# A decoder layer on eight cores: every engine's list of calls in a new order

### What is the reference?

```python
x = layernorm(x + self_attn(x))          # 16 heads of 16, causal, ALiBi, biases
x = layernorm(x + cross_attn(x, ctx))    # 32 heads of 8, ctx of 128 channels, 2-axis rotary on q and k
x = layernorm(x + (silu(x @ wg.T) * (x @ wu.T)) @ wd.T)   # hidden 1024
```

### Which lines change?

Every list is put in a new order; no call is added, removed or altered, but for two bare waits in GpSimd's list (`pool.wait_ge(S.spread[1], ...)` and `pool.wait_ge(C.spread[1], ...)`), which go away. On SP, `load_ffn("wg")` and `load_late(1)` move ahead of the first `shift_row`, `load_ffn("wu")` behind it, and `load_angles()` behind that. On GpSimd the low parts of the weights are spread otherwise. On ScalarE the weight splits move, and `attn_high(S, 0, 0)` goes ahead of exponentials 2 and 3. On VectorE the moves are in the low parts of tile 1, the rotations, and the residual, statistics and norm steps around the cross attention. On PE, the second tile's `max_scores`, the projections of C, and `transpose_input` and `project(1, 0)` move, and the feed-forward's products change places with the last attention calls.

The diff, with what is left out marked by a line of dots:

```diff
@@ -449,11 +449,11 @@
         sp.dma_start(biases[:], a["biases"]).then_inc(s_const, 16)
         sp.dma_start(stream[:].rearrange("p t r e -> p (t r) e"), chunks(a["x_tok"], NT * NP)).then_inc(s_tok, 16)
         store_angles()
+        load_ffn("wg")
+        load_late(1)
+        shift_row(S, 0)
+        load_ffn("wu")
         load_angles()
-        shift_row(S, 0)
-        load_late(1)
-        load_ffn("wg")
-        load_ffn("wu")
         shift_row(S, 1)
...
         load_ffn_down(0)
@@ -530,57 +530,55 @@
             nc.gpsimd.tensor_tensor(h_parts[j][1], hid[n % 2].rearrange("p (h n) -> p h n", h=HPJ),
                                     h_parts[j][0].bitcast(F32), ALU.subtract).then_inc(f_hlo, 1)
 
+        zero_values(S, 0)
         nc.gpsimd.memset(minus_half[:], -0.5).then_inc(s_set, 1)
         pool.wait_ge(s_set, 1)
         nc.gpsimd.memset(ones[:], 1.0).then_inc(s_ones, 1)
-        zero_values(S, 0)
+        sw.split_low(pool, nc.gpsimd, "wo")
+        masks()
+        out_bias(S, 0)
+        cw.split_low(pool, nc.gpsimd, "wv")
+        out_bias(S, 1)
+        ctx_input(0)
         zero_values(S, 1)
-        masks()
-        ctx_input(0)
+        cw.split_low(pool, nc.gpsimd, "wq")
         ctx_input(1)
-        out_bias(S, 0)
-        out_bias(S, 1)
-        cw.split_low(pool, nc.gpsimd, "wv")
         cw.split_low(pool, nc.gpsimd, "wk")
-        sw.split_low(pool, nc.gpsimd, "wo")
+        fw.split_low(pool, nc.gpsimd, "wg", 0)
+        cw.split_low(pool, nc.gpsimd, "wo")
+        fw.split_low(pool, nc.gpsimd, "wg", 1)
+        by_cos(0)
+        inverse_deviation(S, 0, 0)
+        inverse_deviation(S, 0, 1)
+        by_cos(1)
         for done in (*S.qkproj, S.vproj):
             pool.wait_ge(done, NT)
         waits_alone(pool)
         pool.dma_start(K3[C][C.SPLIT:C.ROWS_X].bitcast(F16), a["x_k_rows"].to_broadcast([1, NT, NG * TOK]))\
             .then_inc(C.const_rows, 16)
-        pool.wait_ge(S.spread[1], NT * len(S.spreads(1)))
-        cw.split_low(pool, nc.gpsimd, "wq")
-        cw.split_low(pool, nc.gpsimd, "wo")
-        fw.split_low(pool, nc.gpsimd, "wg", 0)
-        fw.split_low(pool, nc.gpsimd, "wg", 1)
-        by_cos(0)
-        inverse_deviation(S, 0, 0)
         zero_values(C, 0)
-        inverse_deviation(S, 0, 1)
-        by_cos(1)
-        out_bias(C, 0)
         zero_values(C, 1)
         by_cos(2)
         inverse_deviation(S, 1, 0)
         inverse_deviation(S, 1, 1)
-        pool.wait_ge(C.spread[1], len(C.spreads(1)))
+        by_cos(3)
         fw.split_low(pool, nc.gpsimd, "wd0")
         fw.split_low(pool, nc.gpsimd, "wd1")
+        out_bias(C, 0)
         out_bias(C, 1)
...
 
@@ -705,89 +703,89 @@
         high(0, 0, 1)
         high(0, 1, 0)
         high(0, 1, 1)
+        cw.split_high(act, "wk")
+        cw.split_high(act, "wv")
+        sw.split_high(act, "wo")
         high(1, 0, 0)
         high(1, 0, 1)
         high(1, 1, 0)
         high(1, 1, 1)
+        third_copy(act, nc.scalar, S, 1, 1)
         place_v_self(0)
-        cw.split_high(act, "wk")
-        cw.split_high(act, "wv")
-        sw.split_high(act, "wo")
-        third_copy(act, nc.scalar, S, 1, 1)
         place_v_self(1)
+        cw.split_high(act, "wq")
         probs(S, 0, 0)
         probs(S, 0, 1)
-        cw.split_high(act, "wq")
+        fw.split_high(act, "wg", 0)
+        fw.split_high(act, "wg", 1)
+        cw.split_high(act, "wo")
+        attn_high(S, 0, 0)
         probs(S, 0, 2)
         probs(S, 0, 3)
-        cw.split_high(act, "wo")
-        fw.split_high(act, "wg", 0)
-        attn_high(S, 0, 0)
-        fw.split_high(act, "wg", 1)
         plain(0)
         attn_high(S, 0, 1)
-        plain(1)
-        fw.split_high(act, "wu", 0)
-        fw.split_high(act, "wu", 1)
         probs(S, 1, 0)
         probs(S, 1, 1)
         rot_high(0)
         probs(S, 1, 2)
         probs(S, 1, 3)
+        plain(1)
+        attn_high(S, 1, 0)
         input_high(S, 0)
+        fw.split_high(act, "wu", 0)
+        fw.split_high(act, "wu", 1)
+        rot_high(1)
+        attn_high(S, 1, 1)
+        plain(2)
         place_v(0)
-        rot_high(1)
-        plain(2)
-        attn_high(S, 1, 0)
-        place_v(1)
-        fw.split_high(act, "wd0")
-        attn_high(S, 1, 1)
         rot_high(2)
         rows_high(0)
+        input_high(S, 1)
         spread_q(C, 0)
-        input_high(S, 1)
-        fw.split_high(act, "wd1")
+        place_v(1)
         plain(3)
+        fw.split_high(act, "wd0")
         rot_high(3)
         rows_high(1)
         probs(C, 0, 0)
         probs(C, 0, 1)
         spread_q(C, 1)
         probs(C, 0, 2)
+        fw.split_high(act, "wd1")
         probs(C, 0, 3)
         probs(C, 0, 4)
         probs(C, 0, 5)
         probs(C, 0, 6)
+        attn_high(C, 0, 0)
         probs(C, 0, 7)
-        attn_high(C, 0, 0)
...
@@ -972,77 +970,77 @@
         low(0, 0, 0)
         low(0, 0, 1)
         third_copy(dve, nc.vector, S, 0, 0)
+        spread_q(S, 0)
+        third_copy(dve, nc.vector, S, 0, 1)
         low(0, 1, 0)
         low(0, 1, 1)
-        third_copy(dve, nc.vector, S, 0, 1)
-        spread_q(S, 0)
         low(1, 0, 0)
+        low(1, 0, 1)
         maxima(S, 0, 0)
         maxima(S, 0, 1)
         maxima(S, 0, 2)
         maxima(S, 0, 3)
+        third_copy(dve, nc.vector, S, 1, 0)
         shifts(S, 0)
-        low(1, 0, 1)
-        third_copy(dve, nc.vector, S, 1, 0)
         low(1, 1, 0)
+        spread_q(S, 1)
         low(1, 1, 1)
-        spread_q(S, 1)
         normalise(S, 0, 0)
         maxima(S, 1, 0)
         maxima(S, 1, 1)
         attn_low(S, 0, 0)
-        normalise(S, 0, 1)
         maxima(S, 1, 2)
         maxima(S, 1, 3)
+        normalise(S, 0, 1)
         add_residual(S, 0, 0)
         shifts(S, 1)
         statistics(S, 0, 0)
+        swapped(0)
         attn_low(S, 0, 1)
-        swapped(0)
+        by_sin(0)
+        rotated(0)
         add_residual(S, 0, 1)
         statistics(S, 0, 1)
         normed(S, 0, 0)
-        by_sin(0)
-        rotated(0)
+        rot_low(0)
         normed(S, 0, 1)
-        rot_low(0)
+        normalise(S, 1, 0)
         swapped(1)
         by_sin(1)
+        attn_low(S, 1, 0)
         input_low(S, 0)
         rotated(1)
-        normalise(S, 1, 0)
+        add_residual(S, 1, 0)
         normalise(S, 1, 1)
         rot_low(1)
-        attn_low(S, 1, 0)
+        statistics(S, 1, 0)
+        attn_low(S, 1, 1)
         swapped(2)
         by_sin(2)
-        add_residual(S, 1, 0)
+        add_residual(S, 1, 1)
         rotated(2)
-        statistics(S, 1, 0)
-        attn_low(S, 1, 1)
+        statistics(S, 1, 1)
+        normed(S, 1, 0)
         rot_low(2)
+        normed(S, 1, 1)
         rows_low(0)
         third_copy(dve, nc.vector, C, 0, 0)
+        input_low(S, 1)
         spread_q(C, 0)
-        add_residual(S, 1, 1)
-        statistics(S, 1, 1)
+        fw.split_low(dve, nc.vector, "wu", 0)
         maxima(C, 0, 0)
-        normed(S, 1, 0)
-        normed(S, 1, 1)
         maxima(C, 0, 1)
-        input_low(S, 1)
-        fw.split_low(dve, nc.vector, "wu", 0)
         maxima(C, 0, 2)
         maxima(C, 0, 3)
-        fw.split_low(dve, nc.vector, "wu", 1)
+        swapped(3)
         maxima(C, 0, 4)
         maxima(C, 0, 5)
+        by_sin(3)
         maxima(C, 0, 6)
         maxima(C, 0, 7)
-        swapped(3)
+        rotated(3)
         shifts(C, 0)
-        by_sin(3)
-        rotated(3)
+        fw.split_low(dve, nc.vector, "wu", 1)
         rot_low(3)
         rows_low(1)
...
@@ -1051,40 +1049,40 @@
         maxima(C, 1, 1)
         maxima(C, 1, 2)
         maxima(C, 1, 3)
+        normalise(C, 0, 0)
         maxima(C, 1, 4)
         maxima(C, 1, 5)
         maxima(C, 1, 6)
         maxima(C, 1, 7)
-        normalise(C, 0, 0)
+        attn_low(C, 0, 0)
...
         normalise(C, 1, 0)
+        input_low(C, 0)
         attn_low(C, 1, 0)
-        input_low(C, 0)
+        normalise(C, 1, 1)
         add_residual(C, 1, 0)
-        statistics(C, 1, 0)
         gated(0, 0)
-        normed(C, 1, 0)
         hidden(0, 0)
-        normalise(C, 1, 1)
+        attn_low(C, 1, 1)
         gated(0, 1)
         hidden(0, 1)
-        attn_low(C, 1, 1)
+        add_residual(C, 1, 1)
+        statistics(C, 1, 0)
+        statistics(C, 1, 1)
         gated(0, 2)
...
+        statistics(F, 0, 1)
+        normed(F, 0, 0)
+        last_hidden_low()
         normed(F, 0, 1)
-        last_hidden_low()
         add_residual(F, 1, 0)
+        add_residual(F, 1, 1)
         statistics(F, 1, 0)
-        add_residual(F, 1, 1)
         statistics(F, 1, 1)
...
@@ -1331,12 +1329,12 @@
         pe.wait_ge(s_bias, 16)
         pe.wait_ge(s_ones, 1)
         bias_first(0, 0)
+        project_raw(0, 0)
         bias_first(0, 1)
-        project_raw(0, 0)
         project_raw(0, 1)
         bias_first(1, 0)
+        project_raw(1, 0)
         bias_first(1, 1)
...
@@ -1350,43 +1348,43 @@
         scores(S, 0, 1)
         attend(S, 0, 0)
```

(59 more changed lines are left out.)

47 lines of the change are left out of this document (20 added, 27 removed).

### Where does the old version spend its time?

The page is one execution under the profiler, slowest core; times in us unless marked ns, Lnnn a source line. Parts: engine busy times, 40 slices in busy tenths (PEclk is TensorE's granted clock), DMA queues, the critical chain, the costliest instruction groups (busy, mean ns, idle before and its releaser), DMA issues.

```text
span 158.8 us, 3653 instructions; the slowest of 8 cores (154.5 to 158.8 us)
## 1 busy us (share of the span) xinstructions
PE 118.7 (75%) x1212; PEld 99.7 (63%) x1212; DVE 100.2 (63%) x203; ACT 69.6 (44%) x112; POOL 53.1 (33%) x62
## 2 busy tenths in 40 slices
PE   1999999884999545025932597768999999999940
PEld 1677765563896533024821585546899999999940
DVE  0319977975437887886996719655365563367552
ACT  2179697745257586603105943234613221523100
POOL 6136506166855731061960000011013340352311
PEclk9999999999569995555555569999999999999995
DMA  3995500795000536400000000000000000001002
GB/s 111 190 322 191 126 10 4 229 262 180 2 0 4 143 104 230 119 0 4 0 0 4 0 4 2 4 6 4 4 0 0 0 4 0 0 4 35 33 0 68
DMA packets 4449, 9.54 MB, mean 60 GB/s; under 512 B 1138, under 2 KB 2290, under 8 KB 4163
## 3 DMA queue, kind: packets, MB, share of 16 engines
q1 hardware_dynamic: 4208, 9.13, 19.8%
q10 hardware_dynamic: 191, 0.18, 0.6%
q0 software_dynamic: 32, 0.01, 0.0%
HBM read 8.18 MB, written 1.08 MB: 58 GB/s over the span
## 4 chain that ended last, share of the span: by engine, by line
PE 52%; DVE 17%; issue 12%; ACT 8%; DMA 6%; DVEq 1%; SPq 1%; POOLq 0%; POOL 0%; ACTq 0%
PE max_scores L1115 5%; DMA q<-in_f_wg 5%; PE max_scores L1116 4%; PE max_scores L1117 4%; PE chain L1115 4%; DVE maxima L856 4%; PE chain L1132 4%; PE chain L1116 4%; PE chain L1117 4%; ACT q_rows L618 3%; PE max_scores L1200 2%; PE pv L1249 2%; PE chain L1122 2%; DVE stream L897 2%; PE max_scores L1132 2%
## 5 line engine op out<-in xcount | busy, mean ns | idle before, releaser
L524 POOL TENSOR_TENSOR rstd<-rstd,minus_half 128x1 f32<-128x1 f32 x12 | 6.8, 564 | 57.8 <-DVE rstd L911 57.8
L648 ACT ACTIVATE probs<-scores 128x512 f32<-128x512 f32 x24 | 13.8, 593 | 9.8 <-PE scores L1230 9.2
L1249 PE MATMUL pv<-values,probs 128*64 128x64 f32 x384 | 16.1, 239 | 2.7 <-ACT probs L648 2.5
L856 DVE TENSOR_REDUCE maxima<-max_scores 128x8 f32<-128x512 f32 x23 | 15.1, 686 | 4.7 <-PE max_scores L1200 4.6
L1249 PEld LDWEIGHTS pv<-values,probs 128*64 128x64 f32 x384 | 14.6, 152 | 4.4 <-issue 3.8
L530 POOL TENSOR_TENSOR attn_w_then_hidden<-s_k,attn_w_then_hidden 128x512 fp32r<-128x512 f32 x7 | 9.0, 1288 | 15.3 <-ACT attn_w_then_hidden L689 15.3
L1200 PE MATMUL max_scores<-x_k,q 96*128 96x64 f16 x128 | 7.3, 217 | 6.4 <-DVE q L848 4.2
L1200 PEld LDWEIGHTS max_scores<-x_k,q 96*128 96x128 f16 x128 | 6.1, 114 | 7.9 <-issue 7.6
L689 ACT ACTIVATE attn_w_then_hidden<-s_k 128x512 fp32r<-128x512 f32 x8 | 5.0, 631 | 13.0 <-DVE s_k L944 13.0
L897 DVE TENSOR_TENSOR stream<-chain,stream 128x256 f32<-128x256 f32 x11 | 4.5, 420 | 8.1 <-PE chain L1117 8.1
L1230 PE MATMUL scores<-q,x_k 97*64 97x256 f16 x64 | 7.1, 322 | 3.2 <-DMA q<-maxima_t 2.8
(11 more groups left out here) (185 smaller groups left out, 370.4 us busy)
## 6 DMA issues: line engine op xcount, KB each, us to landing
probs<-in_late_w SPq DMA_DIRECT2D x2, 512.0 KB, 6.7
q<-in_f_wg SPq DMA_DIRECT2D x1, 1024.0 KB, 8.2
q<-in_f_wu SPq DMA_DIRECT2D x1, 1024.0 KB, 10.5
probs<-in_f_wd SPq DMA_DIRECT2D x2, 512.0 KB, 5.8
x_k<-in_x_T SPq DMA_DIRECT2D x2, 256.0 KB, 5.1
stream<-in_x_tok SPq DMA_DIRECT2D x1, 512.0 KB, 9.6
cos_sin<-cos_sin_table SPq DMA_DIRECT2D x1, 512.0 KB, 5.2
k_split_parts<-k SPq DMA_DIRECT2D x4, 128.0 KB
```

What stands on the lines that cost most here:

```text
L648: nc.scalar.activation(PT[pr][:, bass.ts(x, 512)], psX[k % 2][:], ACT.Exp).then_inc(L.exp, 1)
L856: nc.vector.tensor_reduce(mx[t][:, bass.ts(m, 8)], max_banks(L, t)[m % len(max_banks(L, t))][:].rearrange("p (c k) -> p c k", k=SEQ), AX_X ...
L1249: last = nc.tensor.matmul(psO[pr][(h % 2) * SEQ:(h % 2 + 1) * SEQ, col:col + VW], PT[pr][:, bass.ts(h, SEQ)], vb(L, t)[:, pr, h * L.VS:h * ...
```

### How fast was the old version?

| what | value |
|---|---|
| median of 3 runs | 161.73 us (160.83 to 162.13) |
| the profiled execution | 160.37 us |
| its span, slowest core (2) | 158.8 us; the cores 154.5 to 158.8 us |
| busy in the span | PE 75%, weight loads 63%, VectorE 63%, ScalarE 44%, GpSimd 33% |
| mean granted clock | 0.860 on core 2, 0.86 to 0.90 on the others |
| chain that ended last | PE 52%, DVE 17%, issue 12%, ACT 8%, DMA 6% |

### Faster or slower?

The kernel now needs 8.0% less time.

| kernel | median, us | lowest to highest, us | ratio to before, 95% interval |
|---|---|---|---|
| before | 161.59 | 160.83 to 162.13 | |
| changed | 149.97 | 148.24 to 159.18 | 0.920 [0.914, 0.926] |

The change saves 8% (7.4 to 8.6). Forecast were 148.9 us and 144 to 156. In this text medians take in every execution, and ratios only those that ran within 1.5% of the fastest of their kernel and had no half of the chip slowed at a lower clock (here without 159.18 and 150.77 us). The profiled one took 149.16 us around a span of 147.6, where before 160.37 stood around 158.8.

What follows compares the result with a forecast made beforehand. Bound: the half-idle middle of some 90 us, delaying tile 0's gate product. The ideal walk gains 15.5 us, less 2.7 for clock and meetings: 12.8, so 147.6 profiled, 148.9 with the median's 1.36 added; range 144 to 156.

Steps and rivals of the forecast that it cites:

- Start: PE's first calls to first maxima: reordering costs nothing, `ones` 0.2 us; masks ready at 20, first used at 21.94.
- First scores of tile 1: Self-attention: 46.95 to 41.2, 5.7 us earlier, of which 3.1 from `attn_high` starting sooner and 2.7 from PE's clock.
- Spread and `shifts(C, 0)`: Cross attention, tile 0: `spread_q(C, 0)` 4.5 us earlier at 60.8, `shifts(C, 0)` 11.3 us earlier at 71.8.
- First maximum of tile 1: Cross attention, VectorE: 79.4 for 94.78, 15.4 us earlier, as PE is through its calls when the spread ends.
- `shifts(C, 1)`: Cross attention, tile 1: 87.0 for 101.87, 14.9 us earlier; stage 7.6 us; `wd1` cover for exponential 6 thin, 1.4 us.
- Clock: First open price: PE's clock dropping at 38 to 47 or staying low after 79, 0 to 5.2 us, taken as 1.7.
- Meetings of GpSimd and VectorE: Second open price: VectorE steps stretched beside GpSimd's, nothing to 3.3 us, taken as 1.0; 0.5 by the skill's page.
- Gate product and tail: Feed-forward: gate product at 97.8 for 114.53, 16.7 us earlier; at the end 0.7 and 0.25 us given back.
- (a): Middle: a third to half of the lead lost to hand-overs between in-order engines, 4 to 8 us, 152.5 to 156.5; 0.17.
- (b): Cross attention, 79 to 98: clock stays low, 12 us more less 2.4 of holes, 158.5; sign PEclk 5; 0.08.
- (c): Feed-forward: clock falls, its 24 products take 2.5 us for 1.43, 27 us if all did, so slower; 0.04.
- (d) and (e): (d) VectorE bounds the middle, order does nothing, 161.7, 0.04; (e) both prices nil, 146.2, down to 143, 0.05.

Runs made afterwards that it cites:

- experiment 2: Changed kernel with PE's first bias calls back ahead of the projections and GpSimd's `ones` back ahead of the value zeroes: 146.72 us, ratio 0.911.
- Experiment 7: Kernel before with only SP's queue of loads in the new order, every other list old: 156.86 us, ratio 0.972.
- experiment 8: Kernel before with GpSimd's two low parts of `wd` moved behind `by_cos(3)`: 162.16 us, ratio 0.994.
- Experiment 6: Changed kernel with PE's start and `ones` old, and old order again behind the cross attention's first shifts: 149.31 us, ratio 0.923.
- experiment 9: Changed kernel with PE's start and `ones` old, plus 55 unread filler products in PE's idle places: 144.97 us, ratio 0.896.
- Experiments 10 and 11: Experiment 9's kernel plus five fills in the self-attention, the same kernel on two chips: 153.47 us (ratio 0.948), then 152.64 us (no ratio).
- experiments 1 and 2: First of them: changed kernel with only PE's two bias calls of keys back ahead of the projections, 147.48 us, ratio 0.915; for the other see experiment 2.
- experiment 4: Changed kernel, new start kept, plus 38 unread filler products where PE idles: 148.56 us, ratio 0.923.

### Why was the prediction right, and where it was not?

*Start: missed.* I wrote that PE was busy throughout, "so nothing", and gave `ones` 0.2 us. On four of eight cores the first maxima came 2.0 to 3.8 us later than before. That is the step that failed: I took it that a busy engine does the same calls in the same time in another order. In the old order the second bias product filled the wait for `wq`, and with the projection moved ahead of it core 5 stood 1.30 us. The larger part is the pace: core 5 ran at half pace until 16, and so did core 6 until 14.9, which did not wait for `wq`. What in the order costs the pace is open. `ones` alone: PE begins at 3.49 to 3.51 on every core, where it began at 2.6 to 3.6. With both undone the kernel is 0.9 points faster by the ratio, and 3.3 us by the medians (149.97 and 146.72). The masks were ready at 22.4 for my 20, as late as everything on that core and ahead of their use at 25.18; on core 2 of experiment 2 they were ready at 19.1 for a use at 20.50.

*First scores of tile 1: right in size, two causes.* 5.7 us predicted; from the first maxima on the stages took 10.1 and 9.4 for 9.8 and 9.5. Experiment 7 gives 4.1 of the slowest core's lead (47.3 to 43.2) to the queue of loads alone, clock of 38 to 47 included. I had not seen that the queue's worth is largest on the slowest core: in the medians S1 moves by 3.9 us with the old start (45.8 to 41.9, experiment 2), of which the queue alone gives 2.9.

*Spread and `shifts(C, 0)`: right.* The stage was walked at 11.0 and took 10.4. The bound by stretched steps is shown by experiment 8. Experiment 6 measured 149.31 for the 149.9 of the walk.

*First maximum of tile 1: right*, 3.3 for 2.9. *`shifts(C, 1)`: 9.9 for 7.6*, with waits of VectorE for PE of 1.19, 1.46, 0.46, 0.52 and 0.26 us between the maxima. Its cover held (no exponential waited for `wd1`), but PE at half clock sets this stage: with the clock held it takes 7.8 (experiment 9). I had put that into a price.

*The prices.* Clock: taken 1.7 of 0 to 5.2; experiments 2 and 9 differ by 2.5 at the gate product in the median (100.0 and 97.5) and by 1.5 points in the time, 2.4 us. It was undersized by 0.7. Meetings of GpSimd and VectorE: taken 1.0; no norm and no low part of the changed kernel is stretched, so about 0. The Trainium skill, SBUF: State Buffer, Who interferes with whom, has GpSimd and VectorE exclude each other from a shared pair of ports, for which a reduce never contends; the trace agrees: 0.73 us for two norms alone, 2.88 beside a low part, and maxima at 1.28 to 1.29 a pair beside `f_wd_lo`. The estimate of 0.5 that I had worked out by that page was nearer than my 1.0. Without the loss of the start the ideal walk's 97.8 for the gate product is met within 1.1 us on every core of experiment 9 (96.7 to 98.8).

*Gate product and tail: right*, 10.7 for 10.8. Given back at the end were 0.4 us for 0.95.

So that the forecast came within 1.1 us of the measured time is in part luck. On the slowest core of the profile my sum gives a span of 146.0 us (158.8 - 12.8), and it was 147.6. The start took 3.0 more than my 0.2, and the clock about 0.8 more than my 1.7 (2.5 against the same stages of experiment 9); against them stood the meetings, priced 1.0 too high, the tail, 0.5 too high, and other stages that were some 0.7 shorter than walked.

*The rivals.* (a) Hand-overs took none of it: the stages agree. (b) The clock did stay low from 72 to 85, and the sign that I had named for it came, PEclk 5 in the slices where the second tile's cross attention starts; but it cost 2.5 us, not 10. (c) did not come in the profiled execution; its 27 us should read 26 (24 times 1.07). Experiments 10 and 11 show a lower clock through the feed-forward, but at 0.81, and under full work, not because the stretch got sparser. (d) and (e): no.

### What carries over to other kernels?

Walk each new list by hand from measured durations, and take no call as free to move because its engine is busy: here the order of PE's first eight calls made some cores 2 to 5 us late. Look for the loads on a queue behind a compute-dependent wait: here reordering one DMA queue was worth 4.5 of 13 us. And read all cores, since the slowest sets the time and a wait that differs between cores costs its maximum.

### What did the runs show of the chip?

PE began at half pace although the granted clock stood at 1.00 in every stretch from 2 us on: eight 256-column projections took 3.7 us, later 1.9 to 2.0. In experiments 1 and 2, with two projections back to back, the first row at full pace starts between 9.8 and 14.0 us on all 16 cores. With the new start (the changed kernel twice and experiment 4) it starts at 9.1 to 11.6 us on 14 cores, at 14.7 to 15.9 on five and at 20.5 to 21.3 on five, and never between. The hole does not decide it: with one of 1.30 us it came at 15.9 (core 5 of the changed kernel), with one of 1.17 at 11.6 (core 4 of experiment 4), and with none at 20.6 (core 5 of the changed kernel's second run).

In the middle, fills of the holes held 2.4 GHz on all cores of experiment 9. The stretch from `transpose_input(S, 1)` to the gate product took 38.6 to 38.8 us then, and 40.5 to 42.0 in the changed kernel with much of it at 1.2 GHz, although VectorE was busy for over 90% of 62 to 72 us.

The granted clock of 0.81 is neither of the two levels. The Trainium skill, TensorE: Matmul & The Clock Gate, Seeing it yourself, tells of a current limit at 13/16 of the clock (0.81) that takes a whole die once three of its four cores run dense matmuls, and holds while the load lasts. The level and the holding agree with the rows (0.81 from 19 us to the end). The reach does not: here it took pairs of neighbouring cores, in four executions a single pair, while the other pair of the same die ran at 0.99.
